# A two-layer graph network with an LSTM-like recurrence: weight preparation as stages of its own, other PSUM banks, another order of the first loads, other first and last turns

## The chip, the cores and the metric

The kernel runs on one core of a Trainium2 chip. The metric is the device time of one execution in microseconds (us). The five instruction streams are PE (TensorE, matrix products), DVE (VectorE), ACT (ScalarE), POOL (GpSimd) and SP (SyncE, here only DMA issues). ACT and SP have a DMA queue each (q10 and q1 in the rows).

## The reference

```python
x = x + gnn(layernorm(x), adj)         # relu(x @ W_upd + mean over neighbours of x @ W_msg + bias)
x = x + slice_hydra(layernorm(x))      # softmax slices ("slc"), a bidirectional state-space block ("hyd", "dt", "gate")
x = x + attention(layernorm(x), adj)   # masked graph attention ("att"), elu
x = x + recurrence(layernorm(x))       # 256 steps: c = h*c + i*g; h = o*tanh(c)
```

x is 32 graphs x 256 nodes x 128 features. Some weights reach the chip raw: layer norm's centring and the bias row are folded into them ("fold": a product with a 128x128 constant, plus one with a one-row bias), W_x is multiplied by W_slice and divided by the temperature to give the slice logits' weight, a_1, a_12, a_2 and W give the bilinear form of the attention, and the recurrent V is split into three bf16 shares and one f16 copy.

## The kernel before

The first three layers are one software pipeline in `graphs`. 32 graphs go in 16 pairs. Each phase (gnn, slc, hyd, dt, gate, att) is a list of stages per engine, and waits on the others by semaphores (`Signals`). `ORDER` says in which order an engine runs its stages in one turn of the pipeline; a phase lags behind gnn by the number of turns in `LAG`. Turns 0 to 4, where not all phases run yet, are written out as `FIRST_TURNS`: for each engine a string of phase names, each word standing for the next stage of that phase ("gnn*5" is the next five). Eleven full turns run in a hardware loop, and the rest is written out as `LAST_TURNS`. An engine runs its stream in order, so a stage whose wait is not fulfilled holds everything behind it.

Weight preparation has no stages of its own before: it hangs in pair 0's ordinary stages, at `if isinstance(i, int) and i == 0`. On PE: the gnn fold ahead of `gnn_norm`; `multiply_weights` (W into WT, and W_x by W_slice: "products") behind `gnn.hidden1`; `fold_logits` ahead of `slc_norm`; `fold_rest` (u of the recurrence, att) ahead of `slc_pooled(0)`. On DVE: `scale_weights` behind gnn rows, `make_logits` ahead of the slc rows, copies of u and att inside `slc_norms`. On ACT: exp of A behind `slc_norm`, the scaling of w_out ahead of `hyd_z`. On POOL: `split_v`. The waits that matter below stand in `scale_weights`:

```python
dve.wait_ge(slice_loaded, SLICE_LOADED)
V.tensor_scalar(clamped_temp, temp, 1e-6, None, ALU.max).then_inc(clamped, 1)
dve.wait_ge(weights_loaded, LOADED)
```

`slice_loaded` counts four loads (slice_raw, x_raw, late_raw, fx_raw), `weights_loaded` three (small, uv_raw, u_row). The gnn chain of pair 0 behind it on DVE is degree, inverse, scale, mixed for half c of the pair, twice, then the addition to X. After the graphs, `recurrence` takes 64 chunks of four steps, which hang on each other. It isn't touched.

Of the kernel before, what the change touches and what calls it, by code (L numbers as in the profile page):

```python
# [28 lines left out]
ALU = mybir.AluOpType  # L29
# [58 lines left out]
def started(i):  # L88
# [95 lines left out]

LAST = max(LAG[phase] + late for table in ORDER.values() for phase, _, late in table)
FIRST_TURNS = {
    "sync": """
        gnn*2 att gnn dt gnn dt gnn dt*2 att*2""",
    "tensor": """
        gnn*5 slc*3 gnn slc gnn*2 slc gnn slc*2 gnn slc*3 hyd slc*2 dt hyd slc*2 hyd slc*2 hyd*2 dt gnn slc*2  # L190
        gate gnn gate gnn gate gnn hyd gate hyd*2 slc*2 gnn slc hyd*3 slc hyd gnn slc*2 hyd*2 slc hyd slc dt slc
        hyd*2 slc gnn slc att hyd slc att*2 dt gate att slc att gnn slc gate*2 hyd att hyd*2 gnn slc gate att
        slc hyd gnn hyd*2 att slc hyd slc att hyd*2 slc*2 gnn dt hyd*2 slc*2 hyd att slc hyd slc dt att*2 gnn
        att*2 slc*2 hyd gnn hyd*2 gate gnn""",
    "scalar": """
        gnn*5 slc gnn slc*2 gnn slc gnn slc*5 hyd dt slc dt slc*4 hyd gnn dt hyd gnn slc gnn*2 hyd slc*2 hyd*2
        gate slc*2 hyd*3 slc hyd*2 slc*2 hyd gnn slc dt gnn dt slc*2 hyd att gnn slc hyd slc att dt att slc att
        hyd att slc hyd*2 gnn hyd att slc att slc gate hyd gnn att hyd att*2 hyd slc hyd att slc hyd dt slc*2 dt
        gnn slc hyd slc att hyd dt att*2 slc hyd att*2 gnn slc hyd*2 gnn slc att*2 gate att hyd att*2""",
    "vector": """  # L200
        gnn*13 slc*3 gnn*2 slc gnn*2 slc*13 gnn slc*2 gnn slc gnn*7 slc*6 gnn*3 slc dt*2 gnn dt*5 hyd dt*2 hyd
        dt*3 slc dt*2 slc dt slc dt slc*2 hyd slc*2 hyd slc*4 hyd slc hyd slc*3 gnn slc gnn hyd*3 gnn*2 hyd gnn
        gate hyd gnn*3 hyd gnn slc*2 gnn*3 slc*2 hyd slc gnn slc hyd att slc att*2 dt*2 hyd dt*2 att dt*5 hyd
        slc hyd dt slc*2 dt*2 slc dt*3 slc dt slc*2 hyd slc*2 att slc*2 hyd slc*3 hyd att slc att slc hyd att
        hyd*2 gnn hyd gnn att gate hyd gnn*2 hyd att*2 gnn*2 slc*2 gnn*2 slc gnn*2 hyd slc att gnn slc gnn slc*2
        att*2 gnn att*2 hyd att*2 dt att dt hyd dt hyd dt*3 att dt att dt*6 hyd dt*3 slc*3 hyd*2 slc*2 hyd slc
        att slc*2 att slc att slc hyd*2 gnn hyd gnn*2 att slc gnn att*2 hyd gate hyd att slc*2 gnn*2 hyd slc gnn
        att slc*2 hyd gnn att gnn""",
    "gpsimd": """
        gnn slc gnn slc hyd slc*4 gnn slc dt*2 slc*3 hyd*5 gnn hyd slc hyd att slc dt slc dt slc*2 hyd*6 slc gnn  # L210
        att""",
# [1732 lines left out]
```

## Time and profile before

| what | value |
|---|---|
| median of 3 runs | 1247.68 us (1245.01 to 1248.84) |
| the profiled execution's own time | 1243.37 us |
| its span, first to last instruction | 1241.6 us |
| mean granted PE clock | 0.973 of full |
| PE busy | 1079.7 us (87%) |
| DVE, ACT, POOL busy | 900.9, 552.5, 341.1 us |

Busy time is the time in which an engine had an instruction running. The granted clock is in parts of full speed: 0.50 is 1.2 GHz, 1.00 is 2.4 GHz. A row of a timeline gives start, length, engine, line, operation, output <- inputs, the count (an f32 product appears as two instructions), and in brackets the idle time ahead of it with what ended it. Idle time counts only on the engine that sets the pace there.

### The profile page before, as it was taken

How to read it: one execution, taken by the hardware profiler on the slowest of the kernel's cores; microseconds unless marked ns; L12 is line 12 of the kernel's file. 1: busy time of each engine (PE TensorE's matmuls, PEld its weight loads, DVE VectorE, ACT ScalarE, POOL GpSimd, SP SyncE). 2: the span in 40 equal slices, each digit the busy share in tenths (PEclk: the TensorE clock that was granted, in tenths of full speed). 3: DMA queues.
4: the chain of work that ended last, by engine and by line, in shares of the span. 5: the costliest groups of instructions: out<-in, count | busy, mean ns of one | idle time of the engine just before them, and what ended most of it. 6: DMA issues, size and time to landing. Idle time of an engine off the chain costs nothing. (4 is left out here: it accounts for less than half of the span.)

```text
span 1241.6 us, 34008 instructions
## 1 busy us (share of the span) xinstructions
PE 1079.7 (87%) x10209; PEld 824.6 (66%) x10209; DVE 900.9 (73%) x3723; ACT 552.5 (45%) x1912; POOL 341.1 (27%) x344
## 2 busy tenths in 40 slices
PE   4899999999999999999999986578888888888875
PEld 2477888878888887888788685355555555555553
DVE  1687888889889888988987863366666666666665
ACT  1254555455545545554654542233333333333333
POOL 0333443354344344434434421000000000000000
PEclk9789999999999999999999998699999999999998
DMA  9010022011111201202110010000000000000000
GB/s 368 18 35 18 23 57 61 26 34 60 29 56 34 60 25 34 60 26 59 35 43 27 19 44 26 19 22 18 21 17 21 18 20 19 19 19 19 20 19 14
DMA packets 36418, 48.50 MB, mean 39 GB/s; under 512 B 3954, under 2 KB 28915, under 8 KB 35988
## 3 DMA queue, kind: packets, MB, share of 16 engines
q1 hardware_dynamic: 35364, 39.98, 11.1%
q10 hardware_dynamic: 1008, 7.94, 1.6%
q8 instruction: 25, 0.41, 0.1%
q14 instruction: 21, 0.17, 0.0%
HBM read 39.25 MB, written 8.65 MB: 39 GB/s over the span
## 5 line engine op out<-in xcount | busy, mean ns | idle before, releaser
L1858 PEld LDWEIGHTS bank<-h_parts,v_rec 128*128 128x128 bf16 x2304 | 75.0, 96 | 178.1 <-DVE h_parts L1733 178.0
L1858 PE MATMUL bank<-h_parts,v_rec 128*128 128x32 f16 x2304 | 100.1, 178 | 89.8 <-DVE h_parts L1733 89.8
L1842 PE MATMUL bank<-v_rec 128*128 128x384 bf16 x759 | 165.5, 327 | 0.0
L1419 PE MATMUL bank<-statesT,w_in 128*128 128x128 f32 x1152 | 149.0, 279 | 0.3 <-ACT statesT L958 0.3
L1419 PEld LDWEIGHTS bank<-statesT,w_in 128*128 128x128 f32 x1152 | 139.9, 193 | 11.5 <-issue 9.3
L1805 POOL TENSOR_TENSOR rstd<-var,root 128x1 f32<-128x1 f32 x64 | 34.7, 542 | 397.6 <-DVE var L1700 397.6
L1778 ACT ACTIVATE factor<-bank 128x32 f32<-128x32 f32 x256 | 51.1, 200 | 203.2 <-PE bank L1863 203.2
L1727 DVE TENSOR_TENSOR_SCAN cell<-factor,addend 128x64 f32<-128x64 f32 x256 | 74.8, 292 | 74.1 <-ACT addend L1780 61.8
L1203 POOL TENSOR_TENSOR shares<-expo,ssum 128x512 f32<-128x512 f32 x64 | 79.6, 1245 | 151.0 <-DVE ssum L664 147.9
L1733 DVE TENSOR_TENSOR h_parts<-o_gate,tanh_c 128x32 f16<-128x32 f32 x256 | 49.3, 193 | 76.0 <-ACT tanh_c L1784 76.0
L1834 PE MATMUL bank<-rowsT,u_rec 128*128 128x128 f32 x384 | 91.2, 321 | 0.4 <-ACT rowsT L1772 0.4
L1784 ACT ACTIVATE tanh_c<-cell 128x32 f32<-128x32 f32 x256 | 58.8, 230 | 70.4 <-DVE cell L1727 70.4
L1842 PEld LDWEIGHTS bank<-v_rec 128*128 128x128 bf16 x759 | 69.9, 98 | 18.9 <-issue 0.3
L1379 PE MATMUL bank<-w_logits,rowsT_slc 128*128 128x512 f32 x128 | 67.7, 617 | 0.8 <-ACT rowsT_slc L958 0.8
L1510 PE MATMUL bank<-gated,w_out 128*128 128x128 f32 x512 | 60.1, 276 | 2.7 <-DVE gated L833 2.7
L1533 PE MATMUL bank<-spread,sharesT 128*128 128x128 f32 x512 | 60.7, 277 | 1.4 <-ACT spread L1097 1.4
L1863 PE MATMUL bank<-h_parts,v_near 128*128 128x32 f16 x768 | 61.5, 181 | 0.0
L1390 PE MATMUL bank<-shares,rows_slc 128*128 128x512 f32 x128 | 61.1, 602 | 0.3 <-POOL shares L1203 0.3
L1510 PEld LDWEIGHTS bank<-gated,w_out 128*128 128x128 f32 x512 | 58.4, 192 | 3.1 <-DVE gated L833 2.0
L1834 PEld LDWEIGHTS bank<-rowsT,u_rec 128*128 128x128 f32 x384 | 57.9, 191 | 3.3 <-ACT rowsT L1772 0.7
L1533 PEld LDWEIGHTS bank<-spread,sharesT 128*128 128x128 f32 x512 | 58.4, 192 | 1.8 <-ACT spread L1097 1.7
L1226 POOL TENSOR_TENSOR seed<-consts,dtv 128x520 f32<-128x520 f32 x32 | 33.9, 1064 | 82.1 <-DVE dtv L773 82.1
(228 smaller groups left out, 2514.6 us busy)
## 6 DMA issues: line engine op xcount, KB each, us to landing
dec<-decay_scratch SPq DMA_DIRECT2D x32, 261.0 KB, 3.9
adj_a<-in_adj SPq DMA_DIRECT2D x16, 512.0 KB, 4.7
adj_t<-in_adj SPq DMA_DIRECT2D x16, 512.0 KB, 4.0
x_scratch<-X SPq DMA_DIRECT2D x32, 128.0 KB, 1.9
x_in<-x_scratch SPq DMA_DIRECT2D x64, 64.0 KB, 1.8
out<-x_out SPq DMA_DIRECT2D x64, 64.0 KB
X<-in_x ACTq DMA_DIRECT2D x1, 3584.0 KB, 24.0
w_in<-in_w_in ACTq DMA_DIRECT2D x1, 2336.0 KB, 11.8
```

The costliest lines, as they stand in the source:

```text
L1203: Q.tensor_tensor(heads(shares[:, n, :]), heads(expo[:, n % 2, :]), broadcast(ssum[:, 1, n, :], 2, G), ALU.mult).then_inc(*s["slc_pool"].g ...
L1379: T.matmul(bank[3 - n % 2][:, :], rowsT["slc"][:, n * 128:(n + 1) * 128], pairs[:, :, ::-1] if n // 2 else pairs, start=True, stop=True).t ...
L1390: last = T.matmul(bank[3 - b][:, :], rows["slc"][:, 2 * b + k, :], shares[:, 2 * b + k, :], start=(k == 0), stop=(k == 1))
L1419: last = T.matmul(psum[:, (j % KT) * 128:(j % KT + 1) * 128], w["in"][:, k, j * 128:(j + 1) * 128], statesT[:, k, :], start=(k == 0), stop ...
L1510: last = T.matmul(bank[4][:, m * 128:(m + 1) * 128], w["out"][:, k, m * 128:(m + 1) * 128], gated[:, k, :], start=(k == 0), stop=(k == KT ...
L1533: last = T.matmul(bank[4][:, n * 128:(n + 1) * 128], sharesT[:, m, n * 128:(n + 1) * 128], spread[:, n // 2, m, :], start=(m == 0), stop=( ...
L1727: V.tensor_tensor_scan(out=cell[:].rearrange("p b e -> p (b e)"), data0=factor[:].rearrange("p b e -> p (b e)"), data1=addend[:].rearrange ...
L1784: S.activation(tanh_c[:], cell[:, :, 1], ACT.Tanh).then_inc(*rec.give(f"tanh_c{k}"))
L1834: last = T.matmul(gates[q % 2][g][:, 0:C], w["u"][:, g * F:(g + 1) * F], rowsT[:, q % 2, :], start=True, stop=False, skip_group_check=True)
L1842: T.matmul(bank[6][:, C:4 * C], w["v"][:, 0, 0:F], w["v"][:, n, :], start=True, stop=True)
L1858: T.matmul(gates[q % 2][g][:, k * B:(k + 1) * B], w["v"][:, share, g * F:(g + 1) * F], h_parts[:, 0, :], start=False, stop=True, skip_grou ...
L1863: T.matmul(gates[q % 2][g][:, k * B:(k + 1) * B], w["v_near"][:, g * F:(g + 1) * F], h_parts[:, 1, :], start=False, stop=True, skip_group_ ...
```

## The change

A pseudo-phase "prep" gets stages on all engines. `PREP` names each with the stage of pair 0 that it precedes for a planner; the order that runs is that of the words "prep" in the new `FIRST_TURNS`. The steady turn (`ORDER`) is unchanged, `EARLY` is 0, and the loop has the same eleven turns. The products and folds write banks 1 and 4 to 7 in place of 1 to 7. small, uv_raw and u_row move from SP's queue to ACT's, ahead of the large weights; gnn_raw moves to the head of ACT's queue; pair 1's X comes behind them. Waits for `weights_loaded`, `ready` and `split` are added ahead of the first readers. `LAST_TURNS` is another order as well.

```diff
 FIRST_TURNS = {
     "tensor": """
-        gnn*5 slc*3 gnn slc gnn*2 slc gnn slc*2 gnn slc*3 hyd slc*2 dt hyd slc*2 hyd slc*2 hyd*2 dt gnn slc*2
+        prep*2 gnn*5 prep*2 slc*3 gnn slc gnn*2 slc gnn prep slc*2 gnn slc*3 hyd*2 dt slc hyd slc hyd slc*2 hyd
...
+PREP = {engine: [tuple(word.split("<")) for word in words.split()] for engine, words in {
+    "sync": "loads<gnn.stats",
+    "tensor": "gnn<gnn.norm products<gnn.messages0 logits<slc.norm fx<slc.pooled0 u<slc.states att<slc.states",
+    "scalar": "loads<gnn.adjacency neg_A<slc.logits0 out<gate.z",
+    "vector": "gnn<gnn.rows temp<gnn.degree0 WT<gnn.degree0 raw<gnn.degree0 logits<slc.rows small<slc.max0 fx<slc.sum3 u<slc.norms att<slc.norms",
+    "gpsimd": "near<hyd.bias high<hyd.bias rest<hyd.bias middle<hyd.bias rest2<hyd.bias low<hyd.bias",
+}.items()}
...
-        gnn_loads = [(w["consts"][:], t_in["consts"]), (raw_gnn, t_in["gnn_raw"]), (rows_raw, t_in["rows_raw"])]
+        gnn_loads = [(rows_raw, t_in["rows_raw"]), (w["consts"][:], t_in["consts"]), (raw_gnn, t_in["gnn_raw"])]
...
                         for dst, src in slice_loads[2:]:
                             sp.dma_start(dst, src).then_inc(slice_loaded, 16)
-                        for dst, src in loads:
-                            sp.dma_start(dst, src).then_inc(weights_loaded, 16)
...
-                def scale_weights():
+                def prep_temp(i):
                     dve.wait_ge(slice_loaded, SLICE_LOADED)
                     V.tensor_scalar(clamped_temp, temp, 1e-6, None, ALU.max).then_inc(clamped, 1)
+                    dve.wait_ge(clamped, 1)
+                    V.reciprocal(temp, clamped_temp).then_inc(ready, 1)
...
+                def prep_small(i):
                     dve.wait_ge(weights_loaded, LOADED)
                     V.tensor_scalar(w["conv"], w["conv"], 0.5, None, ALU.mult)
...
                     last.then_inc(*slc.give("norms"))
-                    if isinstance(i, int) and i == 0:
-                        dve.wait_ge(prod, PROD["u"])
-                        V.tensor_copy(w["u"][:], bank[4][:, 0:3 * F]).then_inc(ready, 1)
-                        dve.wait_ge(prod, PROD["att"])
-                        V.tensor_copy(w["att"][:], bank[7][:, 0:2 * F])
-                        V.tensor_copy(w["bilinear"][:], bank[7][:, 2 * F:3 * F]).then_inc(ready, 1)
...
+                def prep_loads(i):
+                    for dst, src in gnn_loads[2:]:
+                        act.dma_start(dst, src).then_inc(gnn_weights_loaded, 16)
+                    for dst, src in slice_loads[:2]:
+                        act.dma_start(dst, src).then_inc(slice_loaded, 16)
+                    for dst, src in loads:
+                        act.dma_start(dst, src).then_inc(weights_loaded, 16)
+                    act.dma_start(X[:, TP * F:2 * TP * F], t_in["x"][:, TP * F:2 * TP * F]).then_inc(second_x_loaded, 16)
+                    for name in ("in", "out", "fin"):
+                        act.dma_start(w[name][:].rearrange("p k n -> p (k n)"), t_in[f"w_{name}"]).then_inc(large_loaded, 16)
+                    act.dma_start(X[:, 2 * TP * F:], t_in["x"][:, 2 * TP * F:]).then_inc(x_loaded, 16)
...
+                def prep_products(i):
                     pe.wait_ge(slice_loaded, SLICE_LOADED)
                     pe.wait_ge(ready, READY["gnn"])
-                    T.matmul(bank[2][:, 2 * F:3 * F], raw_W, w["fold"], start=True, stop=True).then_inc(prod, 1)
+                    T.matmul(bank[7][:, 0:F], raw_W, w["fold"], start=True, stop=True).then_inc(prod, 1)
...
+                def prep_logits(i):
+                    pe.wait_ge(ready, READY["raw"])
+                    fold(bank[4][:, :], raw_logits, row_logits).then_inc(prod, 1)
+
+                def prep_fx(i):
+                    fold(bank[5][:, :], raw_fx, row_fx)
+                    T.matmul(bank[6][:, 0:F], a_12T, WT, start=True, stop=True).then_inc(prod, 1)
```

What the order strings do is seen in the streams themselves. The first place is PE's start. Here vals with consts is a fold of the gnn weights or W into WT, bil with attT the W_x by W_slice products, rows_gnn the transposes of pair 0's rows, hid with adj_f the messages. Before:

```order
L1298 MATMUL bank<-vals,consts 128x256
L1300 MATMUL bank<-fin 128x256
L1285 MATMUL bank<-consts,rows_gnn 128x128 x4
L1344 MATMUL bank<-w_gnn,rowsT_gnn 128x256 x4
L1306 MATMUL bank<-consts,vals 128x128
L1309 MATMUL bank<-bil,attT 128x64 x8
L1312 MATMUL bank<-bil 1x64 x8
L1358 MATMUL bank<-hid,adj_f 128x129 x8
L1298 MATMUL bank<-e_t,consts 128x512
L1300 MATMUL bank<-fin 128x512
L1319 MATMUL bank<-leak,vals 128x128
L1298 MATMUL bank<-e_t,consts 128x512
```

After:

```order
L1344 MATMUL bank<-fin 128x256
L1354 MATMUL bank<-consts,vals 128x128
L1357 MATMUL bank<-bil,attT 128x64 x8
L1360 MATMUL bank<-bil 1x64 x8
L1329 MATMUL bank<-consts,rows_gnn 128x128 x4
L1394 MATMUL bank<-w_gnn,rowsT_gnn 128x256 x4
L1406 MATMUL bank<-hid,adj_f 128x129 x8
L1342 MATMUL bank<-e_t,consts 128x512
L1344 MATMUL bank<-attT,fin 128x512
L1342 MATMUL bank<-e_t,consts 128x512
L1344 MATMUL bank<-fin 128x512
L1370 MATMUL bank<-leak,vals 128x128
```

The products stand ahead of pair 0's transposes now, and the logits' fold ahead of that of fx.

The second place is DVE between pair 0's rows and its first degree stage, with the semaphores waited for (bil is the temperature, e_t the raw logits' weight, leak WT). Before:

```order
L549 TENSOR_SCALAR bil<-bil 128x8 [waits slice_weights_loaded]
L551 TENSOR_SCALAR w_small<-w_small 128x15 [waits weights_loaded]
L552 TENSOR_SCALAR w_small<-w_small 128x5
L553 TENSOR_SCALAR w_small<-w_small 128x4
L555 COPY w_states<-consts 128x1 x8
L557 COPY leak<-bank 128x128 [waits weights_product]
L559 RECIPROCAL bil<-bil 128x8 [waits temperature_clamped]
L585 TENSOR_SCALAR deg<-bank 128x2 [waits gnn_pe]
```

After:

```order
L563 TENSOR_SCALAR bil<-bil 128x8 [waits slice_weights_loaded]
L565 RECIPROCAL bil<-bil 128x8 [waits temperature_clamped]
L569 COPY leak<-bank 128x128 [waits weights_product]
L579 TENSOR_TENSOR attT<-bank,fin 1x4x64 [waits weights_ready,weights_product]
L579 TENSOR_TENSOR attT<-bank,fin 1x4x64
L583 TENSOR_TENSOR e_t<-bank,bil 128x4x64 x2
L585 TENSOR_TENSOR attT<-attT,bil 1x512 [waits weights_ready]
L619 TENSOR_SCALAR deg<-bank 128x2 [waits gnn_pe]
```

The wait for `weights_loaded` has left this place, and the making of the raw logits' weight, which stood behind X before, has come in.

The third place is PE in the last turns, around the last pair's hyd chain: cT,bT and xs,w_small are its stage cb, mix,xtok its stage y, gated,w_out its out, spread,sharesT its add; rowsT_att, e_t and vals,attT belong to the attention of the pair before. Before:

```order
L1566 MATMUL bank<-rowsT_att,bil 128x256 x2
L1411 MATMUL bank<-consts,shares 128x128 x8
L1419 MATMUL bank<-statesT,w_in 128x128 x8
L1461 MATMUL bank<-cT,bT 64x64 x2
L1464 MATMUL bank<-xs,w_small 32x128 x4
L1419 MATMUL bank<-statesT,w_in 128x128 x4
L1576 MATMUL bank<-consts,e_t 128x128 x4
L1285 MATMUL bank<-consts,xs 128x128 x4
L1469 MATMUL bank<-consts,skip_parts 128x8
L1576 MATMUL bank<-consts,e_t 128x128 x4
L1586 MATMUL bank<-vals,attT 128x128 x8
L1493 MATMUL bank<-mix,xtok 64x64 x16
```

After:

```order
L1509 MATMUL bank<-cT,bT 64x64 x2
L1512 MATMUL bank<-xs,w_small 32x128 x4
L1329 MATMUL bank<-consts,xs 128x128 x4
L1517 MATMUL bank<-consts,skip_parts 128x8
L1614 MATMUL bank<-rowsT_att,bil 128x256 x2
L1465 MATMUL bank<-statesT,w_in 128x128 x8
L1457 MATMUL bank<-consts,shares 128x128 x4
L1541 MATMUL bank<-mix,xtok 64x64 x16
L1624 MATMUL bank<-consts,e_t 128x128 x4
L1558 MATMUL bank<-gated,w_out 128x128 x16
L1549 MATMUL bank<-ones,sq_sum 128x1 x2
L1624 MATMUL bank<-consts,e_t 128x128 x4
```

Stage cb comes ahead of one att product, a gate projection and a group of share transposes, and both e_t groups and vals,attT go behind y.

## Rows read from the trace of the kernel before

**Rows 1.** Busy time by stage; columns: length, engines, granted PE clock, DMA share, GB/s

```profile
0.00:46.00 46.00, 24.26 (x81) 13.88 (x81) 14.11 (x70) 5.75 (x9) 4.42 (x16) 0.81 0.66 260
...
75.00:191.20 116.20, 112.82 (x961) 93.66 (x960) 98.91 (x335) 62.66 (x133) 52.53 (x45) 1.00 0.13 36
191.20:672.70 481.50, 474.18 (x3995) 397.44 (x3995) 415.77 (x1431) 260.61 (x562) 208.50 (x176) 1.00 0.15 41
672.70:740.00 67.30, 62.80 (x521) 52.25 (x520) 52.09 (x173) 32.28 (x77) 21.01 (x20) 1.00 0.15 41
740.00:790.10 50.10, 27.32 (x198) 22.65 (x198) 17.24 (x50) 13.79 (x30) 8.15 (x7) 0.79 0.08 22
```

**Rows 2.** Waits from 0 to 46 us: in total, times, the longest

```profile
DVE bil L549 <- DMA e_t<-in_fx_raw: 9.3, 1, 9.3
DVE w_small L551 <- DMA bil<-in_u_row: 8.9, 1, 8.9
```

**Rows 3.** DMA: both queues from 20 to 22 us, an issue, packets from 4 to 6 us

```profile
q10 hardware_dynamic: 27, 0.77, 90.3%
q1 hardware_dynamic: 28, 0.04, 5.0%
...
e_t<-in_fx_raw SPq DMA_DIRECT2D x1, 256.0 KB, 16.1
...
DMA packets 550, 0.89 MB, mean 447 GB/s; under 512 B 192, under 2 KB 405, under 8 KB 534
```

**Rows 4.** Timeline from 15 to 50 us, mostly PE

```profile
15.84 2.05 PE L1344 MATMUL bank<-w_gnn,rowsT_gnn 128*128 128x256 f32 x4 [4.40 <-ACT rowsT_gnn L958]
20.49 0.63 PE L1306 MATMUL bank<-consts,vals 128*128 128x128 f32 x2
23.90 1.85 PE L1358 MATMUL bank<-hid,adj_f 128*128 128x129 f32 x8
30.86 2.06 PE L1358 MATMUL bank<-hid,adj_f 128*128 128x129 f32 x8 [5.12 <-DVE mixed L609]
34.19 0.69 DVE L616 SCALAR_TENSOR_TENSOR X<-mixed,X 128x512 f32<-128x512 f32 x1
36.56 0.80 PE L1319 MATMUL bank<-leak,vals 128*128 128x128 f32 x2
36.63 1.02 POOL L1184 TENSOR_TENSOR rstd_slc<-var_slc,root 128x4 f32<-128x4 f32 x1 [29.51 <-DVE var_slc L515]
40.09 2.07 PE L1298 MATMUL bank<-e_t,consts 128*128 128x512 f32 x2 [2.73 <-DVE attT L574]
44.09 1.11 PE L1285 MATMUL bank<-consts,rows_slc 128*128 128x128 f32 x4
45.98 3.58 PE L1379 MATMUL bank<-w_logits,rowsT_slc 128*128 128x512 f32 x4 [0.77 <-ACT rowsT_slc L958]
49.83 1.02 PE L1379 MATMUL bank<-w_logits,rowsT_slc 128*128 128x512 f32 x2
```

**Rows 5.** Busy time in three stretches by clock (columns as in rows 1)

```profile
20.50:25.40 4.90, 4.90 (x42) 4.34 (x41) 0.00 (x0) 0.59 (x1) 0.00 (x0) 1.00 1.01 428
...
28.90:49.20 20.30, 14.84 (x26) 6.33 (x27) 12.95 (x58) 1.96 (x4) 2.03 (x2) 0.50 0.16 56
...
66.40:73.10 6.70, 5.86 (x31) 4.97 (x32) 4.43 (x24) 2.05 (x5) 2.07 (x2) 0.50 0.00 0
```

**Rows 6.** DVE around pair 0's states, and ACT's scaling of w_out

```profile
65.21 0.55 DVE L676 COPY u_rec<-bank 128x384 f32<-128x384 f32 x1
...
66.43 0.76 DVE L688 TENSOR_TENSOR states<-bank,norms 128x256 f32<-128x256 f32 x2
...
89.39 2.56 ACT L1017 ACTIVATE w_out<-w_out,w_small 128x512 f32<-128x512 f32 x4
```

**Rows 7.** PE in the last turns, ahead of the last pair's y

```profile
742.52 3.49 PE L1586 MATMUL bank<-vals,attT 128*128 128x128 f32 x16 [1.28 <-ACT attT L958]
745.94 0.69 PE L1493 MATMUL bank<-mix,xtok 64*64 64x64 f32 x32
```

More of the change, by code:

```diff
@@ L195 @@
     "scalar": """
[L196 to L199, printed above, removed]
+        prep gnn*5 prep slc*2 gnn*2 slc gnn slc*5 hyd dt slc dt gnn slc*4 hyd*2 gnn dt hyd prep gnn slc*2 hyd
@@ L203 @@
[L203 to L207, printed above, removed]
@@ L212 @@
+        prep*2 dt slc*2 hyd*2 slc*2 hyd*4 slc gnn att""",
 }
@@ L240, in run @@
             continue
+        if isinstance(i, int) and i == 0:
+            for name, before in PREP[engine]:
+                if before == f"{phase}.{stage}":
+                    stages["prep", name](0)
         stages[phase, stage](i)
@@ L920, in _ @@
                 turns(dve, "vector", {
+                    **{("prep", name): stage for name, stage in (
+                        ("gnn", prep_gnn), ("temp", prep_temp), ("WT", prep_WT), ("raw", prep_raw), ("logits", prep_logits),
+                        ("small", prep_small), ("fx", prep_fx), ("u", prep_u), ("att", prep_att))},
                     **{(p, "moments"): (lambda i, p=p: layer_moments(p, i)) for p in LAYER_NORMS},
@@ L1008, in slc_sharesT, with prep_out @@
                     return stage
-                def hyd_z(i):
-                    if isinstance(i, int) and i == 0:
-                        act.wait_ge(large_loaded, 16 * LARGE_LOADS)
-                        act.wait_ge(ready, READY["WT"])
-                        for k in range(KT):
-                            last = S.mul(w["out"][:, k, :], w["out"][:, k, :], w["norm"][:, k, :])
-                        last.then_inc(out_scaled, 1)
+                def prep_out(i):
+                    act.wait_ge(large_loaded, 16 * LARGE_LOADS)
+                    act.wait_ge(ready, READY["small"])
+                    for k in range(KT):
+                        last = S.mul(w["out"][:, k, :], w["out"][:, k, :], w["norm"][:, k, :])
+                    last.then_inc(out_scaled, 1)
+                def hyd_z(i):
                     act.wait_ge(*s["gate_pe"].at("z", i))
@@ L1026, in conv @@
                     if isinstance(i, int) and i == 0:
[L1027 removed]
+                        act.wait_ge(ready, READY["small"])
                     if started(i - 1):
@@ L1590, in _ @@
                 turns(pe, "tensor", {
+                    ("prep", "gnn"): prep_gnn, ("prep", "products"): prep_products, ("prep", "logits"): prep_logits,
+                    ("prep", "fx"): prep_fx, ("prep", "u"): prep_u, ("prep", "att"): prep_att,
                     ("gnn", "norm"): gnn_norm, ("gnn", "hidden0"): gnn_hidden(0), ("gnn", "hidden1"): gnn_hidden(1),
```

228 lines of the change are left out of this document (119 added, 109 removed).

## The prediction, made before the changed kernel ran

> **What bounds the kernel now.** I read the busy time by stage first [rows 1]. In the eleven turns of the loop PE is busy 474.2 of 481.5 us, 43.8 us a turn; in the filling turns from 75 us on, 112.8 of 116.2; in the last turns up to 740 us, 62.8 of 67.3. There PE sets the pace. Two stretches are different: the first 46 us, where PE is busy 24.3 us and runs mostly slowly, and 740 to 790 us, where the last pair's stages wait for each other. The recurrence behind that is a chain of its own and isn't touched. So the change can gain by taking idle or slow PE time out of the start, and by starting the last pair's chain sooner. What it saves at the start stays saved: behind it PE works without gaps worth the name, at the same rate.
>
> Next the waits of the start [rows 2]. DVE idles 9.3 us for fx_raw and then, at its next instruction, 8.9 us for u_row. Neither feeds the gnn chain that is queued behind them. The timeline [rows 4] shows the price: the first messages on PE start at 23.90 and take 1.85 us, but their reader is behind DVE's second wait, so the other half's start only at 30.86; X is updated at 34.9 (34.19 + 0.69), the logits' fold starts at 40.09 and pair 0's first logits at 45.98. I take this last mark, "first logits", as the measure of the start.
>
> Why the loads are late is seen in the two queues [rows 3]: from 20 to 22 us they moved 27 and 28 packets, but 0.77 and 0.04 MB. They take equal turns by packet, and SP's small rows stand against ACT's rows of X, 28 KB each.
>
> **The loads after.** Ahead of fx on SP's queue stand X, rows, consts, adj_a and late, with fx 1585 KB; beside them on ACT's gnn_raw, slice, x_raw, small, uv and u_row, 968 KB. With equal turns all of that moves before the first row of w_in has its turn. That is 2.61 MB. Packets of 1 to 3 KB ran at 447 GB/s [rows 3], which gives 5.8 us; data begin at about 1.8 us, and with a slow first microsecond and some 1.5 to 2 us to the waiting engine, fx lands at about 10.5 us in place of 19.5 (issued at 3.4 plus 16.1). I take 10.5, between 9.5 and 14. The Trainium skill, "DMA: Bandwidth & Descriptors", section on bandwidth, speaks against putting many small loads first: a transfer of 1 MB reaches 341 GB/s, smaller ones less. By its figure the 2.61 MB would take 7.7 us and fx would land 1.9 us later. The trace disagrees so far: loads of 38 to 256 KB issued together moved at 447 GB/s.
>
> **Term 1, the start.** PE's stream now has the products ahead of pair 0's transposes, so the whole gnn chain stands behind fx_raw. From there, with the durations of [rows 4], which are those of the 1.2 GHz level (the profile prints 1.00 up to 28.7 us, but four instructions of 256 columns took 2.05 us there, and two of 512, the same work, 1.02 at full clock, so I go by the durations):
> - products 3.4 (20.49 to 23.90);
> - transposes, ACT's copy and the hop back 1.9 (44.09 to 45.98);
> - both hidden pairs 4.65 (15.84 to 20.49) and ACT's copy of the second, 0.9 with its hops: 5.6;
> - first messages and DVE's four stages 3.3: messages to X took 4.0 (30.86 to 34.88), less the addition 0.7;
> - second messages to X 4.0.
>
> X is updated at 10.5 + 18.2 = 28.7, 6.2 sooner. DVE has temperature, WT and the raw logits' weight ahead of degree, about 2.5 us, but these lie under PE's transposes, hidden and message matmuls. PE then folds logits and fx with nothing to wait for: messages end at 26.7, two folds of 4.0 (40.09 to 44.09) and a_12's 0.8 end at 35.5. The slc rows are ready before: X plus 2.8 (34.88 to 37.65, rstd's end) plus about 1.1 for the four tiles of rows is 32.6. Transposes and hop 1.9: first logits at 37.4, against 45.98, a gain of 8.6 if PE stays slow.
>
> It should not all be slow. At 0.50 a pair of 512-column matmuls takes 2.07 us, at full clock 1.02 [rows 4]. The slow level that [rows 5] shows from 28.9 to 49.2 ended 9 us after the folds began at 40.09, with PE at work but for one hop. In the changed kernel PE has work without a pause from the second messages (24.7) to the transposes. If the rise comes in the folds' middle, it halves what is left of them and the transposes, about 3.5 us; if in the transposes, about 1; I take 2.3. So the first logits come at 35.1 and term 1 is **10.9**. Bounds: 5 (fx at 14, all slow) and 16 (full clock already in the products, when the slc rows become the last to arrive). That this term has no sharper value also follows from the Trainium skill, "TensorE: Matmul & The Clock Gate", on what is actually happening in the gate: its window runs freely, so when a rise falls is not the kernel's alone. No run here shows that yet.
>
> **Term 2, pair 0's slices.** In slc_norms DVE copied u, att and bilinear between the norms and their reciprocal: 65.21 to 66.43 [rows 6] is 1.2 us, of which the reciprocal keeps 0.2, so 1.0 goes. The fold of att leaves the place ahead of pooled0: 0.5 for 256 columns (half of 1.02) and 0.4 for the two products of the bilinear form (half of a_12's 0.80), 0.9 [rows 4]. If the clock is up at the first logits, DVE gets them 1.0 sooner. The copies into w_states (1.6 us as an estimate, from u_rec's 0.55 for 384 columns) come in ahead of mixed0, where DVE otherwise waits for messages. Sum 2.9; I take **2.5**, between 0.5 and 3.
>
> **Term 3, the second slow stretch.** From 66.4 to 73.1 PE is busy 5.86 us at half clock [rows 5], after a pause in front of the states' transposes, which wait for the states of [rows 6]. By term 2 this pause is 1 us shorter. Full clock would save up to 2.9; between that and 0 I take **1.0**.
>
> **Term 4, given back.** The att fold now stands in the filling turns, where PE is full: **-0.9**. The scaling of w_out on ACT goes ahead of a hidden copy; its four instructions are 2.6 us [rows 6]. Before it stood three stages later, with PE full; I take 0, at worst -2.6. split_v on POOL is spread between shares, on an engine busy 52.5 of 116.2 us [rows 1]: 0.
>
> **Term 5, the last turns.** Before, the last pair's y started at 745.94, as PE came out of vals,attT, which took 3.49 us at half clock [rows 7]. After, one att product (two matmuls of 256), four of a gate and four share transposes go from ahead of cb to behind it, about 2.2 us at full clock, and vals,attT and one group of e_t no longer stand ahead of y. But y also needs skip, diag and mix, about 6 us on DVE and POOL behind skip, so it can't win all of it: about 3.5. On the other side vals,attT now stands ahead of the last add, where PE waits for the norm in any case, and some of its 1.7 us (half of 3.49) shows: 0.5 given back. **3.0**, between -2 (vals,attT slow in front of the add, no gain before) and 6 (part of the 4.5 us that PE idles up to 740 [rows 1] goes too).
>
> **Sum.** 10.9 + 2.5 + 1.0 - 0.9 + 3.0 = 16.5 us. Against the profiled execution's own 1243.4 this is 1226.9. The median of the runs is 4.3 us above that execution, so I put the sum against the median: 1247.7 - 16.5 = **1231** us.
>
> **The rivals.**
> - *Full clock early.* PE is busy in one piece from the products through the transposes, 4.6 us, about as long as from 20.5 to 25.4 [rows 5]. If the rise comes there, term 1 is 16 and term 3 full: total 16 + 2.9 + 2.9 - 0.9 + 3 = 24, 1224 us. Against it: hops to ACT lie between the hidden matmuls, 0.8 us each by that from 45.20 to 45.98 [rows 4]. 0.12.
> - *Given back in filling.* PE full from 75 us on assumes that the new order of the first turns has no more gaps than the old one's 3.4 us. Pair 1's X now comes behind states and copies on DVE; w_out stands ahead of a copy on ACT. If the gaps come to 9 us in place of 3.4, or the clock stays low through the start, the gain is 4 to 11: around 1240 us. 0.22.
> - *It doesn't do what it says.* The preparation was never the limit, since PE's work is the same and only its order differs; then the gain stays under 3.7 us, 1247. Against it speak 21.7 idle us of PE in the first 46. 0.04.
> - *Slower: the loop settles on another rhythm.* It repeats its waits, and the way in could put another wait into every turn. Now a turn has 0.7 us of PE idle [rows 1]. Each 1.0 us more costs 11; from 1.5 us a turn on it eats the 16.5, at 2.0 the time is 1253. For it speaks only that the entry is different; against it, that the steady order and every duration are the same. 0.05.
> - *The forecast*, a gain of 11 to 21: 0.57, own range 1226 to 1237.
>
> **How the numbers follow.** About 0.3% (3.7 us) is what a measurement here can tell from no change. Faster holds the forecast, the early clock and the gain partly given back: 0.91. Same 0.04, slower 0.05. The range leaves out the far ends of both sides: 1222 to 1241. It covers fx landing at 14 us, and term 5 at either bound.
>
> **What would show it.** DVE's wait for fx_raw ends at 9.5 to 14 and no wait for u_row is left; the products start there; X is updated at 25 to 30; first logits at 33 to 38 and not 46; the loop's turn is 43.8 us; the last pair's y starts about 3.5 us sooner against the end of the loop. I would be wrong if PE's idle time between 50 and 190 us grew by more than 4 us, if fx landed near 19 again, or if the loop's turn changed.

## The result, and the profile after

| kernel | median | ratio to before, 95% interval |
|---|---|---|
| before | 1246.63 us (1245.01 to 1248.84, 4 runs) | 1 |
| changed | 1239.83 us (1238.09 to 1241.18, 4 runs) | 0.9950 (0.9935 to 0.9966) |
| changed, on another chip | 1239.70 us (1237.29 to 1243.45, 8 runs), before 1245.16 | 0.9960 (0.9946 to 0.9973) |

The changed kernel is faster, by 6.8 us, where 16.5 were forecast. The trace of the kernel before is of an execution 3.3 us below its median and the first trace here of one 1.4 us above, so the traces show less of a gain than the medians. Two traces of it are read below: the first (own time 1241.18 us, span 1239.4) and the one from the other chip (1237.93, span 1236.1), called "the repeat".

The loads came about as forecast. The first fence has VectorE's waits from 0 to 46 us in the changed kernel (in total, times, longest), to be laid beside [rows 2]; the second the issue of fx_raw, with its us to landing, and the stretch from 2 to 12 us (columns as in [rows 1]).

```profile
DVE deg L619 <- PE bank L1406: 9.7, 2, 7.5
DVE stats_gnn L513 <- DMA X<-in_x: 4.4, 1, 4.4
DVE bil L563 <- DMA e_t<-in_fx_raw: 2.7, 1, 2.7
DVE attT L579 <- PE bank L1360: 2.6, 1, 2.6
```

```profile
e_t<-in_fx_raw SPq DMA_DIRECT2D x1, 256.0 KB, 8.6
...
2.00:12.00 10.00, 2.77 (x6) 1.41 (x6) 3.24 (x16) 2.33 (x2) 1.02 (x1) 1.00 1.00 361
```

fx_raw lands 8.6 us after its issue at 2.94, so at 11.5 (11.8 in the repeat), and no wait for u_row is left. What VectorE waits for most now is the messages on PE. The start of the changed kernel, PE unless named, against [rows 4]:

```profile
11.59 0.80 PE L1354 MATMUL bank<-consts,vals 128*128 128x128 f32 x2 [4.24 <-DMA e_t<-in_fx_raw]
17.05 2.05 PE L1394 MATMUL bank<-w_gnn,rowsT_gnn 128*128 128x256 f32 x4 [0.77 <-ACT rowsT_gnn L986]
22.64 2.09 PE L1406 MATMUL bank<-hid,adj_f 128*128 128x129 f32 x8 [0.73 <-ACT hid L986]
26.11 2.06 PE L1406 MATMUL bank<-hid,adj_f 128*128 128x129 f32 x8 [1.38 <-DVE mixed L643]
29.44 0.69 DVE L650 SCALAR_TENSOR_TENSOR X<-mixed,X 128x512 f32<-128x512 f32 x1
34.19 1.09 PE L1329 MATMUL bank<-consts,rows_slc 128*128 128x128 f32 x4 [0.59 <-DVE rows_slc L538]
36.05 3.75 PE L1425 MATMUL bank<-w_logits,rowsT_slc 128*128 128x512 f32 x4 [0.77 <-ACT rowsT_slc L986]
```

The first logits start at 36.05 in place of 45.98. But of these 9.9 us little is left when the loop begins. Its mark is ScalarE's cast of the sixth adjacency: 191.24 us before, 188.06 after. The next fence is the kernel before, from the first logits to the states' transposes and to the loop; the one behind it the changed kernel in the same stretches, and the loop; the third the repeat. In each the second column is the length, the third PE's busy time with its instructions.

```profile
45.98:67.24 21.26, 17.64 (x70) 10.37 (x71) 14.16 (x40) 5.35 (x10) 9.26 (x12) 0.90 0.00 1
...
45.98:191.24 145.26, 138.26 (x1077) 110.87 (x1077) 118.06 (x401) 71.11 (x150) 63.89 (x59) 0.97 0.10 29
```

```profile
36.05:55.70 19.65, 17.20 (x64) 9.60 (x65) 12.37 (x42) 5.25 (x9) 5.97 (x7) 0.90 0.00 1
...
55.70:188.06 132.36, 124.91 (x1013) 104.21 (x1013) 106.29 (x369) 65.97 (x141) 57.34 (x51) 0.95 0.11 31
36.05:188.06 152.01, 142.11 (x1077) 113.81 (x1077) 118.66 (x410) 71.22 (x150) 63.31 (x58) 0.94 0.10 28
188.06:625.64 437.58, 431.10 (x3633) 361.26 (x3632) 379.84 (x1311) 236.94 (x511) 189.85 (x161) 1.00 0.15 42
```

```profile
56.00:182.96 126.96, 119.16 (x1013) 98.77 (x1013) 106.13 (x369) 65.87 (x140) 57.42 (x51) 1.00 0.12 33
36.35:182.96 146.61, 136.34 (x1077) 108.34 (x1077) 118.50 (x410) 71.12 (x149) 63.40 (x58) 0.99 0.10 29
```

The same 1077 instructions on PE take 152.01 us in place of 145.26. The difference of 6.75 has two parts: PE is idle 9.9 us in place of 7.0, and busy 142.11 in place of 138.26, although the work is the same. The repeat tells them apart: it is idle 10.3 us as well (146.61 less 136.34), but busy only 136.34. So the idle time is the same in both executions and goes with the new order of the turns, while the busy time goes with the clock (0.94 granted in the first trace, 0.99 in the repeat). The idle time is in fixed places. The changed kernel, PE first, then ScalarE, then POOL:

```profile
69.89 0.27 PE L1500 MATMUL bank<-consts,dtv 128*16 128x128 f32 x1 [1.15 <-DVE dtv L805]
...
76.03 1.13 PE L1394 MATMUL bank<-w_gnn,rowsT_gnn 128*128 128x256 f32 x4 [0.88 <-ACT hid L986]
...
80.60 0.39 PE L1517 MATMUL bank<-consts,skip_parts 128*128 128x8 f32 x2 [1.12 <-DVE ssum L693]
...
88.32 1.13 PE L1541 MATMUL bank<-mix,xtok 64*64 64x64 f32 x32 [2.88 <-DVE mix L853]
89.38 2.09 PE L1406 MATMUL bank<-hid,adj_f 128*128 128x129 f32 x8
91.26 5.25 PE L1558 MATMUL bank<-gated,w_out 128*128 128x128 f32 x32
...
72.96 2.54 ACT L1044 ACTIVATE w_out<-w_out,w_small 128x512 f32<-128x512 f32 x4
75.41 0.56 ACT L986 COPY hid<-bank 128x512 f32<-128x512 f32 x1
...
82.48 1.97 POOL L1274 TENSOR_TENSOR diag<-consts,skip 128x512 f32<-128x512 f32 x1
```

And the repeat, PE:

```profile
67.52 0.27 PE L1500 MATMUL bank<-consts,dtv 128*16 128x128 f32 x1 [1.50 <-DVE dtv L805]
73.66 1.13 PE L1394 MATMUL bank<-w_gnn,rowsT_gnn 128*128 128x256 f32 x4 [0.88 <-ACT hid L986]
...
78.23 0.39 PE L1517 MATMUL bank<-consts,skip_parts 128*128 128x8 f32 x2 [1.12 <-DVE ssum L693]
85.95 0.69 PE L1541 MATMUL bank<-mix,xtok 64*64 64x64 f32 x32 [2.88 <-DVE mix L853]
86.57 1.16 PE L1406 MATMUL bank<-hid,adj_f 128*128 128x129 f32 x8
87.60 3.81 PE L1558 MATMUL bank<-gated,w_out 128*128 128x128 f32 x32
```

The four waits stand in both, 6.0 and 6.4 us together. In the kernel before, PE's waits between its slow stretch and the loop are four as well, but smaller: 1.12, 0.96, 0.40 and 0.52. The wait for the hidden copy (0.88) comes from the scaling of w_out, which ScalarE does first. Behind the wait for the mixing weights the first trace has a stretch of half clock (87.7 to 94.6 us: messages 2.09, w_out's product 5.25), the repeat none (1.16 and 3.81). The loop itself is unchanged, 437.58 us against 437.66 for ten periods.

Last, the last turns. Before (not shown ahead), then after:

```profile
747.51 3.84 PE L1510 MATMUL bank<-gated,w_out 128*128 128x128 f32 x32 [0.88 <-DVE gated L833]
...
754.66 3.84 PE L1533 MATMUL bank<-spread,sharesT 128*128 128x128 f32 x32 [1.44 <-ACT spread L1097]
763.17 1.11 PE L1285 MATMUL bank<-consts,rows_att 128*128 128x128 f32 x4 [4.68 <-DVE rows_att L523]
```

```profile
740.24 1.13 PE L1541 MATMUL bank<-mix,xtok 64*64 64x64 f32 x32 [3.57 <-DVE mix L853]
...
742.23 5.79 PE L1558 MATMUL bank<-gated,w_out 128*128 128x128 f32 x32
...
751.72 3.74 PE L1581 MATMUL bank<-spread,sharesT 128*128 128x128 f32 x32
760.25 1.11 PE L1329 MATMUL bank<-consts,rows_att 128*128 128x128 f32 x4 [4.79 <-DVE rows_att L538]
```

y starts 5.7 us sooner than in [rows 7], 2.4 of it against the end of the loop (in the repeat only 0.8). Two groups on, at spread, 2.9 are left, which is less than the 3.3 of the loop's end: w_out's product fell into half clock behind a new wait of 3.57 (5.79 in place of 3.84), and e_t and vals,attT, 2.7 us, now lie between y and spread.

### The profile page after: what moved, and what is told of

The parts are those of the page before. It is cut to its first block and busy times, and to the rows that moved or that the text cites. A ratio compares the mean times of both kernels' runs of the same rounds, so it can differ in the third digit from the quotient of the medians.

```text
span 1239.4 us, 34012 instructions
## 1 busy us (share of the span) xinstructions
PE 1083.2 (87%) x10209; PEld 828.9 (67%) x10209; DVE 900.8 (73%) x3723; ACT 552.6 (45%) x1912; POOL 341.4 (28%) x344
## 5 line engine op out<-in xcount | busy, mean ns | idle before, releaser
L1558 PE MATMUL bank<-gated,w_out 128*128 128x128 f32 x512 | 63.4, 285 | 0.0
L1558 PEld LDWEIGHTS bank<-gated,w_out 128*128 128x128 f32 x512 | 62.1, 202 | 0.7 <-issue 0.5
```

Of the source, the lines that this page charges most:

```text
L1558: last = T.matmul(bank[4][:, m * 128:(m + 1) * 128], w["out"][:, k, m * 128:(m + 1) * 128], gated[:, k, :], start=(k == 0), stop=(k == KT ...
```

## The experiments

All ratios are to the kernel before, measured beside it. "Pair" is the pair a stage works on.

**e1: w_out's scaling later.**

```diff
 ACT, first turns (stage of pair)
-... hyd.activate_x(0) prep.out gnn.hidden0(2) slc.logits0(1) ... slc.pooled0(1) hyd.gated(0)
+... hyd.activate_x(0) gnn.hidden0(2) slc.logits0(1) ... slc.pooled0(1) prep.out hyd.gated(0)
```

> The changed kernel, with one stage of ScalarE moved: the scaling of w_out (four instructions, 2.54 us) goes from ahead of pair 2's first hidden copy to behind the copy of pair 1's first pooled group, where ScalarE idles 3.7 us. If that scaling is what makes the mixing weights late (hidden copy 0.9 us late on TensorE, then exponentials, shares, skip and mix in a row, a gap of 2.9 us at 85.4 us, and the half clock behind it), the idle time of TensorE between 70 and 90 us falls from about 6 to 3 us or less, no stretch of half clock stands at 87 to 95 us, and the kernel takes 4 to 6 us less than the changed one: about 1235. If the loss in the filling turns comes from the order of the turns as a whole, it moves by less than 1.5 us: 1238.5 to 1240.

Measured: 0.9965 (0.9953 to 0.9978), 1240.37 us. The trace shows the two smaller waits gone or nearly so: the hidden copy's 0.88 to nothing, the skip's 1.12 to 0.22, PE idle 8.2 us from first logits to the loop in place of 9.9. That is less than the 3 us expected. The wait of 2.88 for mix stayed, and a half-clock stretch followed it again. In the time nothing is seen: 1.7 us less idle time is less than the spread of this kernel's runs, 1239.2 to 1241.1. So my first theory, that w_out's scaling makes the mixing weights late, fell; it makes two smaller waits.

**e2: the changed kernel with the first turns of before.** On every engine the stages stand in the old order, and the preparation's stages where the new kernel has them.

```diff
 PE, first turns
-... prep.u slc.pooled0(0) ... gnn.norm(2) dt.turn(0) gnn.hidden0(2) gate.project0(0) ... prep.att hyd.y(0) gnn.messages1(2) ...
+... prep.u slc.pooled0(0) ... dt.turn(0) gnn.norm(2) slc.logits2(1) ... slc.states(1) prep.att hyd.y(0) ...
 ACT: prep.out ahead of gate.z(0); DVE: prep.u behind slc.states(0)
```

> The changed kernel, with the first turns of the old kernel on every engine; the preparation's stages stand ahead of the same stages as in the changed kernel, but w_out's scaling ahead of pair 0's gate, and the copy of u behind pair 0's states. It tells the order of the first turns from the preparation and the loads. If the new order of the turns is what loses in the filling turns, the loop starts 9 to 11 us sooner than in the old kernel and it takes about 1236 with the new last turns. If the preparation's own place and the clock lose it, the time stays at 1238 to 1242, and the loop starts 3 to 5 us sooner.

Measured: 0.9932 (0.9919 to 0.9945), 1236.72 us. The loop starts at 184.43 us, 6.8 sooner than before although the first logits were only 6.7 sooner (39.26). Nothing is lost between them, which points at the order of the turns. The loop was expected 9 to 11 us sooner; here all the folds ran at half clock (8.7 us with a_12's, in place of 5.6 in the changed kernel's first trace), and the first logits came 3.2 us later than there.

**e3: the changed kernel with the last turns of before.**

```diff
-LAST_TURNS (changed kernel)
+LAST_TURNS (kernel before)
```

> The changed kernel with the last turns of the old one. The prediction's term 5 gives the new last turns 3 us: the time would be 1243. The profiles say that from the end of the loop to the recurrence both orders take as long (the loop ends 3.3 us sooner, the recurrence starts 2.6 us sooner): then it stays within 1 us of the changed kernel, 1239 to 1241.

Measured: 0.9961 (0.9947 to 0.9974), 1239.99 us, against 0.9950 and 0.9960 of the changed kernel: the new last turns are worth nothing that can be told. From the last adjacency cast to the recurrence's first transposition e3 takes 165.3 us, before 165.1, after 165.7, the repeat 167.6.

**e4: the loads alone.** The kernel before, its stages and turns untouched.

```diff
-        gnn_loads = [(w["consts"][:], t_in["consts"]), (raw_gnn, t_in["gnn_raw"]), (rows_raw, t_in["rows_raw"])]
+        gnn_loads = [(rows_raw, t_in["rows_raw"]), (w["consts"][:], t_in["consts"]), (raw_gnn, t_in["gnn_raw"])]
...
-                        for dst, src in loads:
-                            sp.dma_start(dst, src).then_inc(weights_loaded, 16)
...
+                for dst, src in gnn_loads[2:]:
+                    act.dma_start(dst, src).then_inc(gnn_weights_loaded, 16)
+                for dst, src in slice_loads[:2]:
+                    act.dma_start(dst, src).then_inc(slice_loaded, 16)
+                for dst, src in loads:
+                    act.dma_start(dst, src).then_inc(weights_loaded, 16)
                 act.dma_start(X[:, TP * F:2 * TP * F], t_in["x"][:, TP * F:2 * TP * F]).then_inc(second_x_loaded, 16)
```

> The old kernel with the new order of the loads alone. fx_raw should land at about 8.5 to 10 us and the waits of VectorE for fx_raw and u_row fall from 18.2 to under 5 us together. If the loads carry the gain at the start, the first logits come at 36 to 39 us in place of 46.0 and the kernel takes 3 to 7 us less than the old one: 1240 to 1243. If the stages of the preparation carry it, it gains under 2 us.

Measured: 0.9930 (0.9917 to 0.9943), 1235.95 us: 8.7 us less than before: at least what the whole change brings (0.9950 and 0.9960; the first of these intervals overlaps e4's a little, the second doesn't). Its trace, PE:

```profile
24.15 1.92 PE L1300 MATMUL bank<-e_t,consts 128*128 128x512 f32 x2
...
31.53 2.08 PE L1300 MATMUL bank<-e_t,consts 128*128 128x512 f32 x2 [2.74 <-DVE attT L572]
...
37.42 3.75 PE L1381 MATMUL bank<-w_logits,rowsT_slc 128*128 128x512 f32 x4 [0.77 <-ACT rowsT_slc L956]
```

The first fold starts at 24.15, in the changed kernel at 27.96, since the gnn chain doesn't stand behind fx_raw here. What holds this kernel is the second row: the logits' fold waits 2.74 us for VectorE, which makes the raw logits' weight only behind the statistics of X. The changed kernel has that mended, and pays for it with the place of its products. That suggests taking one without the other.

**f1: the changed kernel again.** No edit.

> The changed kernel once more, as it is, so that the others are compared with it on one chip, and to see which part of its trace repeats. The gaps of TensorE ahead of dt's turn (1.2 us), the hidden copy (0.9), the skip (1.1) and y (2.9) are waits for other engines and should stand again; the stretches of half clock may fall elsewhere. 1237.5 to 1240 on this chip (0.995 of before), and the loop starts 2 to 4 us sooner than in the old kernel.

Measured: 0.9960 (0.9946 to 0.9973). The waits stood again, the half-clock stretches of 57 and 87.7 us didn't. The loop started at 182.96 us, 8.3 sooner than before, outside what I expected; in the last turns it lost 2.5 of that (167.6 us in place of 165.1).

**f2: the stages of the preparation with the old turns (e2), and the products behind the hidden groups.**

```diff
 PE, first turns, against e2
-prep.gnn prep.products gnn.norm(0) gnn.hidden0(0) gnn.hidden1(0) gnn.messages0(0)
+prep.gnn gnn.norm(0) gnn.hidden0(0) gnn.hidden1(0) prep.products gnn.messages0(0)
```

> The kernel with the preparation in stages but the first turns of before (e2), with one more step back: TensorE forms the products of x_raw and w_slice behind pair 0's two hidden groups, as in the old kernel, not ahead of pair 0's transposes. The gnn chain then doesn't stand behind fx_raw: the transposes start at 9 us in place of 16.2, X is updated at 26 us in place of 31, and the folds can follow at once, since VectorE makes the raw logits' weight before pair 0's degree. If the place of the products costs at the start, the first logits come at 34.5 to 36 us (39.3 in e2, 37.4 with the loads alone) and it takes 1232 to 1234, the fastest so far. If the start is then bound by the half clock alone, it is the same as e4, 1236.

Measured: 0.9885 (0.9870 to 0.9901), 1230.62 us, 14.5 us less than before and clear of the changed kernel's interval. The first logits come at 32.20, and PE waits for the rows of X, not for fx_raw or a fold. Its folds ran at full clock, which is part of this mark (g3's trace has them at half clock):

```profile
28.27 0.49 PE L1371 MATMUL bank<-leak,vals 128*128 128x128 f32 x2
30.35 1.08 PE L1330 MATMUL bank<-consts,rows_slc 128*128 128x128 f32 x4 [1.59 <-DVE rows_slc L539]
32.20 3.75 PE L1426 MATMUL bank<-w_logits,rowsT_slc 128*128 128x512 f32 x4 [0.77 <-ACT rowsT_slc L987]
```

**f3: the changed kernel, with only the products later**, the same edit as f2's on the new turns.

> The changed kernel, with only the products moved behind pair 0's hidden groups. At the start it should gain what the other kernel of this set gains, 2 to 4 us at the first logits. If the gaps of the new turns are fixed waits, they stand again (6 us together between 57 and 90 us), and it takes 2 to 3 us less than the changed kernel, and 3 us more than the kernel with the old turns. If the gaps only came of the way in, they shrink and it comes within 1 us of that kernel.

Measured: 0.9935 (0.9917 to 0.9953), 1237.27 us. First logits at 32.33 as in f2, but 6 us slower than f2, with intervals apart: that is the price of the new first turns, the places of w_out's scaling and of the copy of u in them included. Their four waits stand again, 1.15, 0.74, 1.11 and 2.88. From the first logits to the loop, f3 and then f2 (length, then PE busy):

```profile
32.33:184.28 151.95, 142.13 (x1077) 113.78 (x1077) 118.61 (x410) 71.15 (x150) 63.27 (x58) 0.94 0.10 28
```

```profile
32.20:177.36 145.16, 137.73 (x1077) 109.66 (x1077) 118.43 (x410) 70.97 (x149) 63.65 (x58) 0.98 0.10 29
```

Of the 6.8 us between these two traces, 2.4 are PE's idle time and 4.4 are the same instructions taking longer at a lower granted clock.

**f4: one load moved in the kernel before.**

```diff
-                act.dma_start(X[:, TP * F:2 * TP * F], ...).then_inc(second_x_loaded, 16)
                 for dst, src in slice_loads[:2]:
                     act.dma_start(dst, src).then_inc(slice_loaded, 16)
+                act.dma_start(X[:, TP * F:2 * TP * F], ...).then_inc(second_x_loaded, 16)
```

> The old kernel with one load moved: pair 1's X (256 KB, in rows of 2 KB) on ScalarE's queue behind slice_raw and x_raw; small, uv_raw and u_row stay on SP's queue behind fx_raw. If it is the order on SP's queue against the large rows of w_in that makes the loads late, fx_raw stays at 17 to 20 us, VectorE waits as before, and the time is that of the old kernel within 1 us. If bytes alone count, slice and x_raw land sooner but nothing else moves either; a gain of over 2 us would speak against both.

Measured: 1.0006 (0.9995 to 1.0016), no change. VectorE waits 8.4 us for fx_raw and 8.9 for u_row. So this move alone doesn't make e4's gain. Which of the others carries it, consts' order, gnn_raw or the three weights' move to ScalarE's queue, wasn't tried one by one.

**g1: two of the new turns' waits closed**, in f3.

```diff
 ACT: prep.out as in e1
 PE, first turns
-gnn.norm(2) dt.turn(0) gnn.hidden0(2) gate.project0(0) slc.logits1(1)
+gnn.norm(2) gnn.hidden0(2) gate.project0(0) dt.turn(0) slc.logits1(1)
```

> The changed kernel with the products behind the hidden groups (f3), and with two of the fixed gaps of its first turns taken out: w_out's scaling behind pair 1's first pooled copy on ScalarE (as in e1), and the turn of dt's rows on TensorE two stages later, behind pair 2's hidden group and a gate's group. The waits for dt (1.2 us), the hidden copy (0.7) and the skip (1.1) should fall from 3.0 to under 1 us; the wait ahead of y, 2.9, stays. If the new turns lose by such fixed waits, it comes 2 us below f3's 0.9935 of before: 0.992. If they lose by when the clock falls, it stays within 1 us of f3.

Measured: 0.9907 (0.9894 to 0.9920), 1234.70 us, 3.5 us below f3 by the ratios, the intervals overlapping a little. PE's idle time from first logits to the loop is 8.6 us (146.64 long, 138.04 busy) in place of 9.8; the waits for dt and the hidden copy are gone, one of 0.74 for the copy of rowsT_gnn is new, the skip's is down to 0.24, mix's 2.88 stands. So 1.2 us of the 3.5 are idle time, and the rest is not seen as waits.

**g2: w_out's scaling early, in f2.**

```diff
 ACT, first turns, against f2
-... gnn.hidden0(2) ... hyd.skip(0) prep.out gate.z(0)
+... prep.out gnn.hidden0(2) ... hyd.skip(0) gate.z(0)
```

> The fastest kernel so far (f2), with one step taken from the changed kernel: w_out's scaling on ScalarE ahead of pair 2's first hidden copy. If that place costs what e1's trace shows it to cost there (1.8 us of TensorE's idle time), it comes to 0.990 of before and its trace has a wait of about 0.9 us for the hidden copy, which f2's doesn't have. If it is free, as the prediction took it, 0.9885.

Measured: 0.9896 (0.9881 to 0.9910). The trace has the wait, and the time is 1.3 us above f2's, which the intervals don't settle:

```profile
70.82 1.13 PE L1395 MATMUL bank<-w_gnn,rowsT_gnn 128*128 128x256 f32 x4 [1.27 <-ACT hid L987]
```

**g3: the fold of u in PE's gap**, in f2.

```diff
 PE, first turns, against f2
-prep.fx slc.norm(0) ... gnn.messages0(1) prep.u slc.pooled0(0)
+prep.fx prep.u slc.norm(0) ... gnn.messages0(1) slc.pooled0(0)
```

> f2 with TensorE's fold of u and its row (1.7 us) moved ahead of pair 0's slc transposes, where TensorE waits 1.6 us for the rows, from between the last logits and the pooled groups. If the start is bound by the rows and not by TensorE, the first logits stay within 0.5 us of f2's 32.2, the states' group comes 1.2 to 1.7 us sooner against them, and the kernel takes 1 to 1.5 us less than f2: 0.9875 of before. If the clock is at its lower level there, the fold takes 3.4 us, the logits come 1.8 us later, and nothing is gained.

Measured: 0.9882 (0.9859 to 0.9905), 1232.25 us, the same as f2, with runs from 1226.1 to 1235.6. The profiled one, of 1235.58 us, is the second case of the expectation, only more so: all folds at the lower clock, logits at 37.43. With the folds at half clock they, and not the rows of X, come last.

```profile
24.11 1.92 PE L1343 MATMUL bank<-e_t,consts 128*128 128x512 f32 x2
25.96 2.07 PE L1345 MATMUL bank<-attT,fin 1*128 1x512 f32 x2
...
37.43 3.45 PE L1426 MATMUL bank<-w_logits,rowsT_slc 128*128 128x512 f32 x4 [0.77 <-ACT rowsT_slc L987]
```

**h1: f2 with the last turns of before.** Edit as in e3.

> The fastest kernel (f2) with the last turns of the old kernel, so that only the loads and the preparation's stages are new. In the traces so far the old last turns take 165.1 to 165.5 us from the last pair's adjacency cast to the recurrence and the new ones mostly 165.7: the new ones start the last pair's y sooner, but nothing behind it. If that holds, it takes 0 to 0.5 us less than f2, 0.988 to 0.989 of before, which also repeats f2's measurement. If the new last turns are worth the 3 us of term 5, it is 0.991.

Measured: 0.9893 (0.9877 to 0.9910), 1232.25 us. No difference from f2 that can be told, and a second measurement of the same start.

## Why the prediction was off

The time was right to 9 us and inside the range; the gain was forecast at 16.5 and was 6.8. What happened is the rival "Given back in filling", about 1240, which had 0.22. That the time fell into the range says little, since the range was centred 9 us lower. By the steps, from mark to mark (the first trace's span is 2.2 us shorter than before's; the repeat's 5.5):

| step | forecast | first trace | repeat |
|---|---|---|---|
| term 1, to the first logits | +10.9 | +9.9 | +9.6 |
| term 2, to the states' transposes | +2.5 | +1.6 | +1.6 |
| terms 3 and 4, from there to the loop | +0.1 | -8.4 | -3.0 |
| the loop | 0 | +0.1 | +0.1 |
| term 5, last turns | +3.0 | -0.6 | -2.5 |
| recurrence | 0 | -0.4 | -0.4 |
| sum | +16.5 | +2.2 | +5.5 |

**The loads** were right: fx at 11.5 us, in the bounds of 9.5 to 14, u_row's wait gone. I had set the rate at 447 GB/s, from two microseconds of [rows 3]; from 2 to 12 us the queues moved 361, in the repeat 351. The Trainium skill, "DMA: Bandwidth & Descriptors", section on bandwidth, gives 341 GB/s for a transfer of 1 MB. As a rate this, which I had set aside, was the nearer one; for the landing the two estimates, 10.5 and 12.4, were equally far from 11.5. The page's figure is for one transfer, so that it fits many small ones may be chance.

**Term 1** held as a sum: 9.9 and 9.6, and 7.9 and 7.2 in the two other kernels with the same start (first logits at 38.05 in e1, 38.83 in e3). Inside the sum, X was updated at 30.13, 1.4 us late, and the folds with a_12's took 5.6 us in place of 8.8, where I had taken 2.3 off. That rise of the clock is luck: it came in the folds of both traces of the changed kernel, and not in e1 and e3. What I saw but did not price by itself is that the change puts the whole gnn chain behind fx_raw. e4 reaches its first fold 3.8 us sooner without that, and f2 against e2 shows the price in the time, 0.0047 of 1245 or 5.9 us (in their traces the folds are slow in e2 and fast in f2, so a part may be the clock's); f3 against f1 3.1 us, where the intervals overlap a little. The loads alone bring the first logits 8.6 us forward, with slow folds; the preparation's stages, with the new banks, add something to the time only in f2, 5.6 us over e4. The banks weren't tried alone.

**Term 2** is the right mechanism and 0.9 smaller. The states' wait fell from 2.27 to 1.35 as forecast, and the att fold left. But the 1.0 for a clock that is up at the first logits didn't come: their four instructions took 3.75 us, before 3.58.

**Term 3** failed. The second slow stretch came again as long as before, from 57.0 to 63.8 us against 66.4 to 73.1, although the pause ahead was shorter. The repeat had none, with the same pause, so the 1.0 can't be counted on either way.

**The step that failed** is "What it saves at the start stays saved: behind it PE works without gaps worth the name". That was read from the order of before, and the first turns were rewritten. I had named the condition, gaps of 9 us in place of 3.4, and gave it 0.22. From the states' transposes to the loop PE is idle 7.5 and 7.8 us in the two traces, in place of 3.4, which is 4.1 and 4.4 more. Its waits there are 6.0 in four rows, and 1.3 in three more; before, 3.0. My sign of being wrong, over 4 us more between 50 and 190 us, missed this, because that window starts at another place of the work in each kernel: in it PE is idle 7.0 us before and 8.8 and 9.2 after.

Laid out by the order of the turns, the idle time of this stretch repeats over all traces: 3.4 before (also in f4 and e4), 4.6 to 4.9 with the old turns and the preparation's stages (e2, f2, g3, h1), 7.4 to 7.8 with the new turns (changed, repeat, e3, f3), 6.0 and 6.1 where w_out's scaling is later in them (e1, g1), and 6.2 where it is early in the old ones (g2). So about half of the difference between the two orders is w_out's place.

The forecast could have been read from the streams: PE's turn of dt stands ahead of pair 2's hidden group, and the copy on ScalarE behind 2.54 us of scaling. g1 is in line with that: these waits are gone or shorter, and the ratio goes from 0.9935 to 0.9907. In the time the new turns cost 6 us (f3 against f2), and idle time is only 2.4 of it. Whether they also bring more half clock on average, or these two traces only differ in it, is not settled: h1 and g2 with the old turns fell to half clock too (w_out's product 5.44 in both). Nor is the rest from g1 to f2, 2.7 us; where the new turns wait 2.88 for mix, the old ones in f2 wait 0.92 for shares and 1.75 for gated, together about as long.

**Term 4**'s zero for w_out's place was wrong, though by less than its worst case of 2.6: 1.7 us less idle time in e1, a wait of 1.27 in g2, and no time that either could show alone. The att fold cost 1.0, the fold and two products standing on PE from 84.40 to 85.44.

**Term 5** failed by 3.6 us in the first trace and 5.5 in the repeat. The lead of y is there, 2.4 and 0.8 us of the 3.5 forecast, but nothing behind it gains: w_out's product ran at half clock behind the wait ahead of y, and the work moved behind y lies in front of spread. From the last adjacency cast to the recurrence the nine traces with the new last turns take 163.9 to 167.6 us, the five with the old ones 165.1 to 165.7. The times say the same: e3 and h1 with the old last turns have 0.9961 and 0.9893, the same kernels with the new ones 0.9950 or 0.9960 and 0.9885.

**The clock** is the rest. The two traces of one kernel differ by 5.1 us at the loop's start, with almost the same waits up to there. By the granted clock the first has 20.4 us at half clock between 15 and 100 us (0.88 granted), the repeat 6.8 (0.96); up to 29.5 us, where both print 1.00 and run slow by their durations, they don't differ. Their PE is busy 142.11 and 136.34 us for the same instructions. So one trace can't size a gain of a few us in this kernel, and my sum of term 1 to tenths had no ground. The Trainium skill, "TensorE: Matmul & The Clock Gate", on what is actually happening in the gate, says that its window runs freely and the turning point varies with it. The repeat (f1) agrees as far as it goes: the half-clock stretches of 57 and 87.7 us stood in one trace and not in the other. No run here shows that the window is the reason.

The rivals "full clock early" (the folds of the changed kernel from 29.72 on did run fast, 1.12 for two of 512, but the first logits then waited for the rows and fell back to 3.75 for four) and "another rhythm" (the loop's period is the same) didn't happen.

## What to carry to other kernels

When a change rewrites an order, read the waits of the new order from its streams, engine by engine, before crediting a gain ahead of it: what hides work in the old order says nothing of the new one. Do the parts alone: here one part, the loads, was worth at least as much as the whole, and the parts that cost, the place of the products and the rewritten turns, could be left out for 14.5 us in all. Work moved ahead of a chain because its own reader wants it early puts the chain behind that work's loads.

## What the runs showed of the hardware

The granted clock in the stretches is not to be trusted ahead of its first change: e4's stretch from 30 to 41 us prints 1.00, while two instructions of 512 columns took 2.08 us and four 3.75. f2's later ones took 1.02 for two.

```profile
30.00:41.00 11.00, 8.71 (x13) 3.15 (x14) 6.61 (x19) 0.92 (x3) 1.01 (x1) 1.00 0.14 55
```

Where the clock falls moves the marks of one kernel: the two traces of the changed kernel lie 5.1 us apart at the loop's start. g3, six runs of one kernel on one chip, lies between 1226.1 and 1235.6 us; only its slowest run was traced, and the mean granted clock, 0.983 in both the fastest and the slowest, doesn't tell why.
